# Spreading the third stage's row sums and e by transposes instead of plain products

## The diff under test

Both spreads are done by a transpose of a column that is read 128 times, instead of a plain product of the same repeated column with the identity matrix. The operands and the waits stay. Each call of `mm` here is a plain f32 matmul.

```diff
                 for c in range(C):
                     of_chunk = e1[:, 0, b * C + c:b * C + c + 1].broadcast_to((P, P))
-                    ins = mm(bank[EB[b % 2]][:, c * P:(c + 1) * P], of_chunk, ident[:], True, True)
+                    ins = pe.transpose(bank[EB[b % 2]][:, c * P:(c + 1) * P], of_chunk, ident[:])
                 ins.then_inc(s_eb, 1)
...
                 for c in range(C):
-                    ins = mm(bank[6][:, c * P:(c + 1) * P], rrec[:, c:c + 1].broadcast_to((P, P)), ident[:], True, True)
+                    ins = pe.transpose(bank[6][:, c * P:(c + 1) * P], rrec[:, c:c + 1].broadcast_to((P, P)), ident[:])
                 ins.then_inc(s_rb, 1)
```

## The program it belongs to

```python
Wh = jnp.einsum('bnf,of->bno', h, W)
ei = Wh @ a1
ej = Wh @ a2
att = ei[:, :, None] + ej[:, None, :]
att = _bn(att, g1, b1)                       # over all batches
att = jnp.where(att >= 0, att, ALPHA * att)
att = _bn(att, g2, b2)                       # over all batches: the second norm
att = jax.nn.softmax(att, axis=2)
att = att * adj
h_prime = jnp.einsum('bij,bjo->bio', att, Wh)
h_prime = _bn(h_prime, g3, b3)
return jax.nn.elu(h_prime)
```

## The kernel as it stood

| | us |
|---|---|
| median of three runs | 828.24 |
| the profiled execution's own time | 824.48 |
| its span | 822.7 |
| TensorE busy | 789.0 (96%) |
| VectorE busy | 643.9 (78%) |
| ScalarE busy | 480.2 (58%) |
| GpSimd busy | 404.4 (49%) |

### One profiled run, no edit

The page is one execution under the profiler, slowest core; times in us unless marked ns, Lnnn a source line. Parts: engine busy times, 40 slices in busy tenths (PEclk is TensorE's granted clock), DMA queues, the critical chain, the costliest instruction groups (busy, mean ns, idle before and its releaser), DMA issues.

```text
span 822.7 us, 15665 instructions
## 1 busy us (share of the span) xinstructions
PE 789.0 (96%) x4681; PEld 637.5 (77%) x4681; DVE 643.9 (78%) x1871; ACT 480.2 (58%) x935; POOL 404.4 (49%) x449
## 2 busy tenths in 40 slices
PE   9899999999999999999999989778999999999995
PEld 7779889889889888888888878668767777766662
DVE  5668768768768867867867875899899999579895
ACT  1354454454544545445544544498999997378873
POOL 0344444444444444444444443101877776159996
PEclk9999999999999999999999999857999999999998
DMA  8021131131131122022032000290123234234422
GB/s 257 27 76 41 65 102 53 49 102 58 44 102 63 39 102 74 28 102 82 20 102 99 3 26 26 73 390 24 50 83 113 87 104 133 73 116 141 141 78 65
DMA packets 50865, 70.19 MB, mean 85 GB/s; under 512 B 3792, under 2 KB 22032, under 8 KB 50704
## 3 DMA queue, kind: packets, MB, share of 16 engines
q1 hardware_dynamic: 50400, 69.65, 25.6%
q10 hardware_dynamic: 432, 0.15, 0.1%
HBM read 52.98 MB, written 16.81 MB: 85 GB/s over the span
## 4 chain that ended last, share of the span: by engine, by line
PE 82%; ACT 7%; POOL 4%; issue 4%; DVE 3%; POOLq 0%; DVEq 0%; ACTq 0%
PE bank L1524 26%; PE bank L1528 11%; PE bank L1529 11%; PE bank L1530 11%; PE wide L1524 7%; PE bank L1754 3%; ACT zT L903 2%; PE wide L1530 2%; PE wide L1528 2%; PE wide L1529 2%; ACT AT L903 2%; PE bank L1767 2%; PE wide L1534 2%; PE bank L1534 2%; PE wide L1767 1%
## 5 line engine op out<-in xcount | busy, mean ns | idle before, releaser
L1528 PE MATMUL bank<-c_hi,conv_hi 128*128 128x256 f32 x416 | 123.1, 296 | 1.2 <-POOL c_lo L675 1.2
L1529 PE MATMUL bank<-c_lo,conv_hi 128*128 128x256 f32 x416 | 117.2, 282 | 0.0
L1530 PE MATMUL bank<-c_hi,conv_lo 128*128 128x256 f32 x416 | 117.1, 282 | 0.0
L681 POOL TENSOR_TENSOR AT_lo<-AT,AT_hi 128x512 fp32r<-128x512 f32 x64 | 82.1, 1306 | 66.7 <-ACT AT_hi L807 66.7
L1528 PEld LDWEIGHTS bank<-c_hi,conv_hi 128*128 128x128 f32 x416 | 78.7, 189 | 8.2 <-issue 7.3
L1529 PEld LDWEIGHTS bank<-c_lo,conv_hi 128*128 128x128 f32 x416 | 78.7, 189 | 0.7
L1530 PEld LDWEIGHTS bank<-c_hi,conv_lo 128*128 128x128 f32 x416 | 78.7, 189 | 0.0
L729 POOL TENSOR_SCALAR zT<-AT,c,d 128x512 f32<-128x512 f32 x62 | 55.0, 892 | 28.6 <-PE bank L1754 18.1
L1219 DVE SCALAR_TENSOR_TENSOR nT<-trT,ghT 128x512 f32<-128x512 f32 x16 | 11.1, 693 | 71.2 <-ACT trT L862 71.2
L720 POOL TENSOR_TENSOR AT<-AT,hidT 128x512 f32<-128x512 f32 x32 | 40.8, 1274 | 47.9 <-ACT hidT L895 47.8
L664 POOL TENSOR_TENSOR x_lo<-x1T,x_hi 128x512 fp32r<-128x512 f32 x16 | 21.8, 1361 | 79.3 <-ACT x1T L803 79.3
(11 more groups left out here) (314 smaller groups left out, 2337.4 us busy)
## 6 DMA issues: line engine op xcount, KB each, us to landing
adj<-adj_t SPq DMA_DIRECT2D x23, 1024.0 KB, 6.9
xk<-x_tok SPq DMA_DIRECT2D x16, 256.0 KB, 2.9
xT<-x_fm SPq DMA_DIRECT2D x16, 256.0 KB, 3.0
x_dram<-c1w SPq DMA_DIRECT2D x16, 256.0 KB, 2.0
wh_dram<-whk SPq DMA_DIRECT2D x16, 256.0 KB, 2.1
ebc<-ei_dram SPq DMA_DIRECT2D x16, 256.0 KB, 3.3
whk<-wh_dram SPq DMA_DIRECT2D x16, 256.0 KB, 2.6
hp_dram<-nT SPq DMA_DIRECT2D x16, 256.0 KB, 2.1
```

Of the source, the lines that this page charges most:

```text
L681: pool.tensor_tensor(ATp[1][:, c, :], AT[:, c, :], ATp[0][:, c, :].bitcast(F32), ALU.subtract).then_inc(s_al, 1)
L1528: pe.matmul(out_, w[0], x[0], start=start, stop=False)
L1529: pe.matmul(out_, w[0], x[1], start=False, stop=False)
L1530: return pe.matmul(out_, w[1], x[0], start=False, stop=stop)
```

## Measured

Run time went down by 1.1%.

The changed kernel takes 818.03 us (median of six runs, 816.77 to 818.92); the kernel before took 826.9 us in six runs (825.52 to 828.54). The ratio is 0.9892, with a 95% interval of 0.9873 to 0.9911: 8.9 us less, and at least 7.4 us less. The profiled execution took 818.92 us with a span of 817.1 us. TensorE's busy time fell from 789.0 to 769.2 us and its matmuls from 4681 to 4553. The 128 that went are 64 from each spread.

A forecast was written before the change was run, and what follows sets the result against it. The prediction took TensorE's queue in the third stage as the bound: 828.24 - 7.1 (row sums) - 0.9 (e) = 820.2 us, taken as 820.8 us with some hand-over loss, range 818.0 to 825.0 us.

The forecast's parts named there:

- this mechanism: Third stage: TensorE's queue limits the kernel, and a transpose should cost half of a plain product there.
- this term, 7.1 us: Third stage, row sums' spread: 0.445 of 0.89 us goes per batch, 16 times, saving 7.1 us.
- The step that failed: the e pass: e pass: only the first spread stands on the chain, 1.72 us; half of it, 0.86 us, is saved.
- The rest of the pass: e pass: ScalarE and VectorE are busy all 10 us, TensorE 7.80; shorter spreads only make TensorE idle more.
- The loss that didn't come: Third stage: a few tenths of a microsecond lost at engine hand-overs, taking the sum from 820.2 to 820.8 us.
- The rival of a period near 7.85 us: Third stage: VectorE or ScalarE's exponentials hold the period; about 3.4 us saved, time about 824.5 us; no separate chance.
- The level it started from: Whole kernel: the sum subtracts the savings from 828.24 us for the kernel before.
- The way to come out slower: TensorE's 0.50 clock from the e pass stays low into the third stage: about 829 us; chance of slower 0.02.

## Afterwards

### Why the prediction was right in its mechanism and wrong in two terms and its starting level

**The main cause.** The row sums' spread is on TensorE's queue, and TensorE is busy for 39.9 of 40 us in the third stage. As a transpose the spread takes 0.44 us a batch instead of 0.89, and the period from one batch to the next fell from 8.06 to 7.60 us. From the first spread to the last it is 709.69 - 587.01 = 122.68 us before and 704.57 - 588.55 = 116.02 us after, 6.7 us less over 15 steps; with the last spread's own 0.445 us that is 16 x 0.445 = 7.1 us. With this half of the change alone the kernel took 818.39 us against 825.82, 7.4 us less. With two plain products (0.44 us) put in behind the faster spread, the period was 8.05 us again and the time 824.74 us. The prediction named this mechanism and this term, 7.1 us, and both held.

**Why a transpose is half as long.** A plain f32 product is recorded as two instructions, a transpose as one. Each is recorded at about 273 ns, but in a full queue they start 0.11 us apart (0.89 us for eight, 0.44 us for four). The Trainium skill, in "TensorE: Matmul & The Clock Gate", Part 4, gives about 275 ns for a 128x128 bf16 transpose inside a kernel; the trace has 273 ns for its f32 ones. The Trainium skill, in the section "Terms" of the same page, calls the transpose mode four times faster for FP32; against the plain product with the identity it was twice here, 0.44 against 0.89 us, and the measurement decides.

**The step that failed: the e pass.** Ahead of the third stage e is spread for all 16 batches, and ScalarE reads each spread. The prediction took a 1.72 us piece of the chain of waits, at 531.96 us, for the first spread and expected half of it, 0.86 us. That piece was the spread of the fourth batch, which comes on TensorE's queue behind a transpose of other data (x2). The pass begins earlier: the first spread started at 522.03 us and ScalarE's first read at 525.34 us. The spreads of the first two batches were done by 522.03 + 2.03 = 524.06 us, and ScalarE waited 2.45 us for VectorE's `tt`. The fourth batch's spread was indeed halved, but only ScalarE's gap there could go, 3.06 - 2.65 = 0.41 us, and 0.34 us of it reached the third stage. So the term was 0.34 us and not 0.86. With e alone spread by transposes the time was 825.61 us against 825.82, a ratio of 0.9995 (0.9985 to 1.0005). The rest of the pass was right: ScalarE and VectorE filled all 10 of 10 us, and TensorE's busy time fell from 7.80 to 3.76 us to no gain.

**The loss that didn't come.** 0.6 us were added to the sum for hand-overs between engines, since VectorE's and ScalarE's busy time of about 7.48 us a period left a margin of only 0.13 us below 7.61. The loop lost nothing: its period is 7.60 to 7.61 us. The 7.48 us was no floor either. With three of the four row-sum transposes left out the period fell to 7.38 us, with VectorE and ScalarE busy 40.00 of 40 us and TensorE waiting about 0.10 us a period for ScalarE. That is the next limit, 0.22 us below 7.60. The rival of a period near 7.85 us, held by one of those engines, is ruled out by both periods.

**The level it started from.** The forecast was 820.8 us; 818.03 was measured, at the lower edge of the stated range. The saving forecast was 7.4 us, and the traces show 7.5. That the two are so close is partly luck: about 0.5 us too much for e and 0.6 us of a loss that wasn't there cancel. The sum started from 828.24 us, the median of three runs of the kernel before, and 21 later runs of it had a median of 825.82 us. From there the forecast saving gives 825.82 - 7.4 = 818.4 us. The range should have allowed for this level: the three runs lay 3 us apart (825.58 to 828.54).

**What stays open.** Between the medians of six runs each, 8.9 us are gone, 1.4 more than the traces account for. The six runs of the kernel before lie in two groups, three at 825.5 to 825.6 us and three at 828.2 to 828.5; their median of 826.9 us lies between them. Against the lower group the difference is 7.5 us, as in the traces, and against the median of the 21 later runs, of which two lay above 828 us, it is 825.82 - 818.03 = 7.8 us. So the extra 1.4 us come from which runs of the kernel before were drawn; why some of them take 2.7 us longer stays open.

**The way to come out slower.** It was feared that TensorE, with less to do in the e pass, would carry its half clock into the third stage. The clock was 0.50 in the pass in both kernels. It rose to 1.00 at about 567 us of the span before and 569 us after, of which about 1.5 us is how far the trace after ran behind at that point. Both times lie inside the run of 92 filler instructions between the pass and the stage, and the clock was 1.00 in the stage.

### What to carry to other kernels

Where a plain f32 product with the identity only moves or spreads data, a transpose of the same repeated column does it in half of TensorE's time (0.11 against 0.22 us for 128 columns here). It pays only where TensorE's queue is the limit: 7.4 us from the row sums in the third stage, 0.3 us in a pass that ScalarE and VectorE fill. Before adding a piece of the chain to a sum, look at what the engine behind it waited for, and before naming an absolute time, at how far apart the runs of the kernel before lie. An engine's busy time per period can overstate what it needs: 7.48 us were read here, and the loop ran at 7.38.

### What the runs showed that was not expected

The granted clock can fall in one execution and hold in another, in a stretch where both run the same program. At 488 to 496 us, after waits of 1.63 and 1.22 us, it was 1.00 in the profile of the kernel before, and 0.83 and then 0.75 in that of the kernel after. The profiles of the four experiments, with the same program there, also show it fallen, to 0.57 to 0.78 over 492 to 496 us, so of six profiles only that of the kernel before held 1.00. From the product behind the second wait to the end of that stage took 512.46 - 490.05 = 22.41 us in the one and 514.34 - 490.60 = 23.74 us in the other: 1.3 us that have nothing to do with the change, since the changed code comes later. Comparing the two spans alone gives 5.6 us, and would have made the change look a quarter smaller than it is.
